# Six weight buffers, experts written out on TensorE, y stores issued by ScalarE, first rows turned earlier

**Profiler page.** One profiled execution on the slowest core, in us unless ns is written; L12 is line 12 of the kernel. 1 busy time (PEld: TensorE's weight loads), 2 busy tenths in 40 slices (PEclk: granted clock), 3 DMA queues, 4 the chain that ended last, 5 costly groups with the idle time before them and its releaser, 6 DMA issues.

```text
span 351.6 us, 9144 instructions
## 1 busy us (share of the span) xinstructions
PE 298.0 (85%) x3115; PEld 197.6 (56%) x3116; DVE 188.9 (54%) x461; ACT 127.5 (36%) x372; POOL 112.7 (32%) x124
## 2 busy tenths in 40 slices
PE   4999799999998999999998359989999899957300
PEld 3767586766675677777777335545555455434200
DVE  0202959798874675244414545656676576643440
ACT  1014076697773234144316103334444333332000
POOL 0000214354453002032000177777777720000460
PEclk9999999899999999999996658999999999998755
DMA  7997000000029930000000113998874996971150
GB/s 250 385 406 260 0 0 3 1 0 2 2 59 406 397 110 2 0 0 2 0 0 8 64 27 78 369 358 297 287 240 125 303 327 228 368 278 26 54 153 9
DMA packets 25588, 51.74 MB, mean 147 GB/s; under 512 B 9200, under 2 KB 14222, under 8 KB 25310
## 3 DMA queue, kind: packets, MB, share of 16 engines
q1 hardware_dynamic: 22974, 48.06, 38.5%
q0 software_dynamic: 2592, 3.38, 3.8%
HBM read 46.26 MB, written 5.18 MB: 146 GB/s over the span
## 4 chain that ended last, share of the span: by engine, by line
PE 68%; DVE 10%; DMA 6%; issue 5%; SPq 4%; POOL 3%; ACT 1%; DVEq 0%; ACTq 0%; POOLq 0%
PE bank L548 23%; PE bank L896 11%; PE bank L914 10%; PE bank L662 5%; DMA wexp<-in_experts 4%; PE bank L700 3%; DVE rstd L1165 3%; PE bank L591 3%; SPq L419 2%; PE bank L686 2%; POOL spec L514 2%; PE bank L778 2%; PE bank L659 2%; PE bank L904 2%; PE bank L781 1%
## 5 line engine op out<-in xcount | busy, mean ns | idle before, releaser
L496 POOL DMA_INDIRECT front<-x_rows,source x66 | 63.4, 961 | 52.8 <-DVEq L1417 33.0
L896 PE MATMUL bank<-wexp,keym 128*32 128x256 f32 x832 | 57.9, 397 | 13.2 <-issue 5.0
L914 PE MATMUL bank<-wexp,keym 128*32 128x256 f32 x832 | 56.8, 390 | 0.0
L896 PEld LDWEIGHTS bank<-wexp,keym 128*32 128x32 f32 x832 | 24.6, 112 | 38.9 <-issue 21.6
L548 PE MATMUL bank<-flows,front 128*128 128x296 f32 x144 | 38.9, 416 | 2.4 <-DVE rot L1208 1.1
L1131 ACT ACTIVATE keym<-keym 128x256 f32<-128x256 f32 x52 | 21.7, 417 | 49.3 <-DVE keym L1464 45.2
L548 PEld LDWEIGHTS bank<-flows,front 128*128 128x128 f32 x144 | 26.8, 190 | 12.4 <-DVE rot L1208 1.6
L1443 DVE STREAM_TRANSPOSE keym<-keym 128x64 f32<-128x64 f32 x53 | 13.0, 245 | 38.1 <-PE bank L896 30.6
L914 PEld LDWEIGHTS bank<-wexp,keym 128*32 128x32 f32 x832 | 23.5, 111 | 9.6 <-issue 0.8
L465 POOL TENSOR_TENSOR patchm<-patchm,rden 111x444 f32<-111x444 f32 (+1 forms) x24 | 20.2, 843 | 23.7 <-DVE rden L1249 23.6
L1464 DVE TENSOR_TENSOR keym<-keym,bias 128x256 f32<-128x256 f32 x52 | 22.1, 425 | 7.4
(11 more groups left out here) (178 smaller groups left out, 469.6 us busy)
## 6 DMA issues: line engine op xcount, KB each, us to landing
wexp<-in_experts SPq DMA_DIRECT2D x16, 2048.0 KB
slot_rows<-zerot SPq DMA_DIRECT2D x1, 2176.0 KB, 24.2
patchm<-in_patches SPq DMA_DIRECT2D x2, 888.0 KB, 9.3
slot_rows<-flows SPq DMA_DIRECT2D x53, 32.0 KB
front<-x_rows,source POOLq DMA_INDIRECT x66, 4.0
front<-in_inproj_w SPq DMA_DIRECT2D x1, 1024.0 KB
front<-in_conv_w SPq DMA_DIRECT2D x1, 1024.0 KB
spec<-in_spec_c SPq DMA_DIRECT2D x3, 256.0 KB, 4.0
```

What stands on the lines that cost most here:

```text
L496: nc.gpsimd.indirect_dma_start(out=xs[:, n, :], out_offset=None, in_=x_chunks, in_offset=bass.IndirectOffsetOnAxis(source[:, n:n + 1], 0)) ...
L896: mm = nc.tensor.matmul(up_bank[j * SUB:(j + 1) * SUB, 0:CH], xsT_now[:, k * SUB:(k + 1) * SUB], w1[:, k, j * CH:(j + 1) * CH], start=k == ...
L914: mm = nc.tensor.matmul(part_bank[j * SUB:(j + 1) * SUB, 0:D], hidT[:, m * SUB:(m + 1) * SUB], w2[:, m, :], start=x == 0, stop=x == HB // ...
```

**Old kernel.**

| what | us |
|---|---|
| time, median of 3 runs | 351.68 |
| the profiled execution: its own time | 353.47 |
| the profiled execution: span in the profile | 351.6 |
| PE busy in the span | 298.0 (85%) |
| DVE busy | 188.9 (54%) |
| ACT busy | 127.5 (36%) |
| PE waited for a weight load at L896 (two times, longest 2.9) | 4.3 |
| ACT waited at L1131 for VectorE's biased tile (48 times) | 45.2 |
| granted TensorE clock, mean | 0.926 |

**Task.**

```python
logits = jnp.einsum('bsd,de->bse', tensor, Wr) + br
probs = jax.nn.softmax(logits, axis=-1)
topv, topi = jax.lax.top_k(probs, NUM_SELECTED)
gate = jnp.sum(jax.nn.one_hot(topi, NUM_BANKS, dtype=tensor.dtype) * topv[..., None], axis=-2)
h = jax.nn.relu(jnp.einsum('bsd,edh->bseh', tensor, W1) + b1)
y = jnp.einsum('bseh,ehm->bsem', h, W2) + b2
out = jnp.einsum('bse,bsem->bsm', gate, y)
```

**Patch.** It makes the ring six buffers: the two new ones lie in memory that earlier stages are done with, so `xrow` moves to another tile, and experts 4 and 5 are loaded before the loop begins. It writes the 16 experts out one after another on TensorE, each with an inner loop over its subtiles. SyncE no longer stores y blocks, it only waits for an expert's last `down` and loads the expert six further on; ScalarE issues the store of each y block itself, behind `y_block`. VectorE turns the first rows (`next_rows(0)`) before it copies the bias table, and copies that table behind the router's softmax instead of ahead of it.

```diff
-RING = 4
+RING = 6
+        mid = sb("mid", [P, PB * TOKENS + 5 * DB * D])
+        spec = mid[:, PB * TOKENS:]
-        wexp = sb("wexp", [P, RING, WCOLS])
-        patchm = sb("patchm", [P, PB * TOKENS])
+        wexp = sb("wexp", [P, 4, WCOLS])
+        patchm = mid[:, 0:PB * TOKENS]
+        ring = [wexp[:, u, :] for u in range(4)]
+        ring += [front[:, (SUBTILES + 2) * DB * SUB:(SUBTILES + 2) * DB * SUB + WCOLS], mid[:, RT * D:RT * D + WCOLS]]
-        xrow = patchm[:, RT * D:2 * RT * D].rearrange("p (t c) -> p t c", t=RT)
+        xrow = keym[:, 0:RT * D].rearrange("p (t c) -> p t c", t=RT)
...
 # SyncE
-            for e in range(RING):
+            def load_expert(e):
+                u = e % RING
+                sp.dma_start(ring[u].rearrange("p (x c) -> p x c", x=PIECES),
+                             experts[e].rearrange("x p c -> p x c")).then_inc(w_in[u], 16)
+            for e in range(4):
                 if e == 1:
                     sp.wait_ge(v_full, VNUM["score", len(UNITS) - 1] + 1)
-                sp.dma_start(wexp[:, e, :].rearrange("p (x c) -> p x c", x=PIECES),
-                             experts[e].rearrange("x p c -> p x c")).then_inc(w_in[e], 16)
-            sp.wait_ge(zeros_ready, 1)
+                load_expert(e)
...
+            sp.wait_ge(v_full, VNUM["fc", 1, DB - 1] + 1)
+            load_expert(4)
+            sp.wait_ge(v_full, VNUM["out", 1, DB - 1] + 1)
+            load_expert(5)
...
-            with sp.Fori(0, EXPERTS // RING - 1) as g:
-                for u in range(RING):
-                    expert(g * RING + u, u, g * RING + (RING + u))
-            for u in range(RING):
-                end = expert(EXPERTS - RING + u, u, None)
-            store_block(end)
+            for e in range(EXPERTS - RING):
+                end = sp.value_load(starts[0:1, e + 1:e + 2], min_val=FEWEST, max_val=SUBTILES)
+                sp.wait_ge(down_done, end + 1)
+                load_expert(RING + e)
...
 # TensorE
-            with pe.Fori(0, EXPERTS // RING - 1) as g:
-                first, end = tiles_of(pe, g * RING)
-                for u in range(RING):
...
+            first, end = 0, expert_end(0)
+            for e in range(EXPERTS):
+                with pe.Fori(first, end - 1) as i:
+                    step(i, e % RING, e % RING)
+                if e < EXPERTS - 1:
+                    following_end = expert_end(e + 1)
+                    pe.wait_ge(w_in[(e + 1) % RING], 16 * ((e + 1) // RING + 1))
+                    step(end - 1, e % RING, (e + 1) % RING)
+                    first, end = end, following_end
+            step(end - 1, (EXPERTS - 1) % RING, None)
...
 # ScalarE
+            def store_block(i):
+                act.wait_ge(y_ready, i + 2)
+                nc.scalar.dma_start(slot_rows[bass.ds(i * SUB, SUB), :].rearrange("t (j c) -> j t c", j=COLS),
+                                    ysb[:, bass.ds(i, 1), :].rearrange("p o c -> p (o c)")).then_inc(y_out, 16)
...
                 fetch_rows(i + 2)
                 y_block(i)
+                store_block(i)
             y_block(end)
+            store_block(end)
...
 # VectorE
             nc.vector.memset(part_bank[:, 0:D], 0.0).then_inc(parts_clear, 1)
             dve.wait_ge(parts_clear, 1)
             dve.sem_inc(hid_biased, 1)
+            next_rows(0)
+            for x in range(2):
+                b = take(("bias", x))
+                nc.vector.tensor_copy(...).then_inc(v_read, 1)     # moved here from ahead of the softmax
             dve.wait_ge(v_read, VNUM["bias", 1] + 1)
-            next_rows(0)
             end = all_subtiles(dve)
```

More of the change, by code:

```diff
@@ L165, in vit_tower_kernel @@
         vec = sb("vec", [P, NVEC])
-        spec = sb("spec", [P, 5 * DB * D])
+        mid = sb("mid", [P, PB * TOKENS + 5 * DB * D])
+        spec = mid[:, PB * TOKENS:]
         specw = spec[:, 0:2 * DB * D].rearrange("p (x k n) -> p x k n", x=2, k=DB)
@@ L891, in up @@
             def up(u):
-                w1 = wexp[:, u, 0:DB * HIDDEN].rearrange("p (k n) -> p k n", k=DB)
+                w1 = ring[u][:, 0:DB * HIDDEN].rearrange("p (k n) -> p k n", k=DB)
                 for k in range(DB):
@@ L908, in down @@
             def down(u):
-                w2 = wexp[:, u, DB * HIDDEN:].rearrange("p (m n) -> p m n", m=HB)
+                w2 = ring[u][:, DB * HIDDEN:].rearrange("p (m n) -> p m n", m=HB)
                 for x in range(HB // COLS):
@@ L937, in expert_end @@
             def expert_end(e):
-                return pe.value_load(starts[0:1, bass.ds(e + 1, 1)], min_val=FEWEST, max_val=SUBTILES)
-            with pe.Fori(0, EXPERTS // RING - 1) as g:
-                first, end = tiles_of(pe, g * RING)
-                for u in range(RING):
[L944 to L949, removed]
-                    first, end = end, following_end
[L951 to L960, removed]
+                return pe.value_load(starts[0:1, e + 1:e + 2], min_val=FEWEST, max_val=SUBTILES)
+            first, end = 0, expert_end(0)
[6 more added lines that the diff above has]
+                    step(end - 1, e % RING, (e + 1) % RING)
+                    first, end = end, following_end
+            step(end - 1, (EXPERTS - 1) % RING, None)
             pe.wait_ge(parts_ready, end + 1)
@@ L1423, in _ @@
                                            in1=below[:, :], op0=ALU.is_ge, op1=ALU.mult).then_inc(member_ready, 1)
[L1424 to L1428, removed]
             dve.wait_ge(exped, 1)
@@ L1453, in _ @@
             dve.sem_inc(hid_biased, 1)
+            next_rows(0)
+            for x in range(2):
+                b = take(("bias", x))
+                nc.vector.tensor_copy(
+                    bias[:, :, x * HB // 2:(x + 1) * HB // 2].rearrange("p s m -> p m s"),
+                    b[:, 0:HB // 2 * SUBTILES].rearrange("p (m s) -> p m s", s=SUBTILES)).then_inc(v_read, 1)
             dve.wait_ge(v_read, VNUM["bias", 1] + 1)
-            next_rows(0)
             end = all_subtiles(dve)
```

**Outcome.** New time over old: 1.0196, so slower.

The changed kernel takes 359.64 us (median of four runs, 356.73 to 359.75) against 351.94 us for the kernel before (351.35 to 352.97). The ratio is 1.0196, with a 95% interval of 1.0138 to 1.0253: slower, by about 2%. Medians and ratios here and in the table of the experiments take only a kernel's executions within about 1.5% of its fastest, since some executions of most kernels took a few per cent longer.

What follows compares the result with a forecast made beforehand. The prediction took TensorE to set the expert loop's pace, about 1.93 us a subtile, nearly all matmuls. From 351.7 us it took 10 us of savings and added 5 us for stores on ScalarE: 346.5 us, range 340 to 357.

Steps and rivals of the forecast that it cites:

- Six buffers save 6 us at the end of the loop: Last two experts' `up`: each load starts two experts sooner, ending idle times of 1.40 and 2.94 us; about 6 us less.
- Turning the first rows earlier saves 2 us: Before the first `up`: softmax and turn of the rows move ahead of the bias table's last copy; 2 us less.
- The written-out experts save 2 us: TensorE's group loop: two returns of about 1.3 us each shrink to an ordinary step between experts; about 2 us less.
- The store delays the relu by 0.1 us in each of 52 subtiles, 5 us in all: ScalarE before the relu: issue, wait and address arithmetic need about 1.0 us against 0.92 us idle; 5 us back.
- The way to the other side: Store issue on ScalarE held up while weights stream: 0.3 us more per subtile, about 357 us; slower by over 0.5% 0.21.
- the 16 us of that case: Expert loop: the held-up issue on ScalarE at 0.3 us more in each subtile, giving about 357 us after the savings.

**Why the prediction was wrong.**

The main cause of the slowdown is the store of each y block on ScalarE. With the stores put back on SyncE and all else of the change kept, the kernel took 346.0 us instead of 359.6, and the expert loop from its first relu to its last 104.6 us instead of 116.2 (112.1 before the change). With the stores moved to ScalarE and nothing else changed the kernel before went from 354.1 to 363.9 us. The cost has two parts: the store makes the relu, and `down` behind it, a little late in most subtiles, and while weights stream a few issues are held up for microseconds.

The prediction forecast 346.5 us, with 357 as the upper end. Its sum, 351.7 - 10 + 5, is 346.7. Point by point:

- **Six buffers save 6 us at the end of the loop.** Right in mechanism: TensorE had waited 4.3 us for the last experts' weights and waits for none with six buffers, the stores on either engine. The three steps at those waits took 11.8 us before and 6.3 us in the changed kernel with its stores on SyncE. The ring was not run alone; with four buffers, moving the stores off SyncE ended these waits too.
- **Turning the first rows earlier saves 2 us.** Right: done alone it shortened the stretch from the router to the first relu from 14.3 to 12.4 us; in the changed kernel the stretch was 13.0 us.
- **The written-out experts save 2 us.** Right in mechanism, and more than was counted: three steps of 2.9 to 3.4 us became 1.9 us each, 3.9 us in all. Alone it gave no measurable gain in the kernel's time; a part went into a longer wait for the last weights (6.0 us against 4.3), and its profiled execution reached the loop late. Together the three were put at 10 us; with the stores on SyncE they gave 8.0 us (354.1 to 346.0), after a tail that was 1.4 us longer behind the last stores.
- **The store delays the relu by 0.1 us in each of 52 subtiles, 5 us in all.** This is the step that failed: the stores cost the loop 11.6 us, not 5. The steady part came out about right, partly by luck: the relu was later than forecast (0.34 us behind the bias add in the median subtile instead of 0.11), but not all of it reached TensorE, and with no weight loads in the loop the stores cost 4.6 us (a loop of 109.2 us against 104.6). What the sum put at nothing is the held-up issue. While weights streamed, two store issues on ScalarE took 1.35 and 4.52 us instead of 0.58, and the loop with the loads was 7.0 us longer than without them (116.2 against 109.2).
- **The way to the other side** was named: the issue held up on ScalarE as it was on SyncE, 0.3 us more in each subtile, with a kernel of about 357 us. The mechanism is what happened; the shape and the price were not as described. There were two holds, and behind the long one TensorE stood 3.7 us and then ran some 3 us at the half clock. And the 16 us of that case should have come on top of the 5, which gives about 363 us and not 357; the measured 359.6 lies between. The row with a hold of 2.48 us on SyncE was in hand. There it made no relu wait, though it lies in the chain of SyncE's stores that made the last weights late. The mistake was to price the ordinary issue on an engine on which the long one counts.
- **Not foreseen, and not shown to be the change's:** the profiled execution of the changed kernel reached the router 3.2 us later than that of the kernel before. The granted clock fits this: 0.83 instead of 0.91 from 60 to 80 us, and 0.73 instead of 0.76 from 180 to 200 us. A kernel that is unchanged up to the loop had 0.83 from 60 to 80 us too and was 5.1 us later, and the kernel before itself took 351.5 to 356.7 us in later runs. A part of the measured 7.7 us is probably this spread. Against the 354.1 and 353.1 us that the kernel before took in later series of runs the loss would be 5.6 or 6.5 us; that compares different series and is only a rough bound.

In the two profiled executions the difference of 6.1 us is: 3.2 up to the router, -1.3 from there to the first relu, 4.1 in the loop (11.6 for the stores, -7.5 for the rest), and 0.1 behind it. Behind the router the changed kernel is thus 2.9 us slower, where the prediction had it 5 us faster.

What holds up an issue is not settled. The holds come when SyncE has queued loads of 2 MB one after another (at 218.1, 222.7 and 227.1 us, with the holds at 228.6 and 231.2), while the DMA engines moved 343 to 395 GB/s, and they are gone when the loads are left out. Whether the store's descriptors wait for room in the DMA engines or for what generates them is not shown. The Trainium skill, DMA: Bandwidth & Descriptors, section "Issuing engines are not separate DMA queues", states that DMAs started by the scalar, sync or gpsimd engine run on the same 16 DMA engines and interleave, and that issuing on several saves only the issuing sequencer's time. The first part fits this case, since a store on ScalarE was held for 4.5 us only while SyncE's loads were on their way, though the runs do not show where the two meet. Of the second, this case shows that the issue time saved on SyncE was spent on ScalarE, 0.58 us for each store.

**What to carry to other kernels.**

Before a DMA is moved to a compute engine, look at the longest issue of that line, not its median, and ask who stands behind it: on SyncE a hold of 3.6 us made neither the relu nor TensorE wait, on ScalarE one of 4.5 us stopped TensorE for 3.7. If a compute engine must issue it, put the store where it waits for nothing just begun (here one turn later, which brought the median step from 2.15 back to 1.96 us); it does not shorten a held issue, of which this kernel had one of 4.8 us. And where one tight loop runs through four engines, take a change apart: without the stores' move the other three parts gave 346 us together, but the two of them that were tested singly showed no difference in the kernel's time, and the third was not tested singly.

**What the runs showed of the hardware.**

- A store's issue on ScalarE takes 0.576 us as a rule, but up to 4.8 us when SyncE has issued several loads of 2 MB close behind one another. That ScalarE issues through a queue other than SyncE's does not protect the store. Without those loads no issue but the first (1.2 us) took longer than usual.
- The idle time of the relu was put down to VectorE in the profile (60.1 us), although in the median subtile the bias add had ended 0.34 us before the relu began; DMA-issuing instructions do not count as busy, so an engine's own issue hides in the wait for someone else.
- The point where the router's `at_place` begins varied from 196.4 to 201.6 us between executions whose work ahead of it is the same but for buffers and two early loads, with granted clocks of 0.83 to 0.91 from 60 to 80 us.
